# Reordering the feed-forward turns of a routed transformer layer: transposes ahead, squares behind

## The edit

On TensorE, y of the second batch is transposed between W1's products and W2's products of the first. The rows' work is split: first both batches' rows are transposed, the first into bank 0 and the second into bank 4, then the second `ranks` run, then logits and back-transposes of both batches. On ScalarE the squares of both batches move from the head of the turn to behind the first copy of transposed y; both modulations come before the first tanh. The waits are changed to go with the banks.

```
--- before.py
+++ after.py
@@ -265,6 +265,8 @@
 
             return [(b, n), (b + 1, n + 1)]
 
+        ROW_BANKS = (0, 4)
+
         pairs = [pair_of(2 * k, 2 * (k % 2)) for k in range(NPAIR)]
 
         def all_turns(eng, turn, entered=False):
@@ -801,20 +803,28 @@
                                           scale=rstd_g[:, c_:c_ + 1])
                 last.then_inc(s["xn_ready"], 1)
 
-            def routed(b, n, used):
+            def modulated(b, n, at_=4):
 
                 act.wait_ge(s["r_t"], b + 1)
-                act.activation(H2T[n % 2], bank(4, SEQ), ACT.Identity, bias=modT[:, 0, b:b + 1], scale=modT[:, 1, b:b + 1]
+                act.activation(H2T[n % 2], bank(at_, SEQ), ACT.Identity, bias=modT[:, 0, b:b + 1], scale=modT[:, 1, b:b + 1]
                                ).then_inc(s["r_tev"], 1)
+
+            def scored(b, n, used):
+
                 act.wait_ge(s["r_lg"], b + 1)
                 if not at(b, 0, 1, 2, 3):
                     act.wait_ge(s[f"scat{n}"], used * (16 * TPB * TOPK))
                 act.activation(th[n % 2][:, :, :].rearrange("p t e -> p (t e)"), bank(5, TPB * NE),
                                ACT.Tanh, scale=0.5).then_inc(s["r_th"], 1)
 
-            def copies(b, n):
+            def routed(b, n, used):
+
+                modulated(b, n)
+                scored(b, n, used)
+
+            def copies(b, n, at_=4):
                 act.wait_ge(s["r_bk"], b + 1)
-                act.activation(ROWS[n][:, :, :, 0:D], bank(4, SEQ).rearrange("p (t d) -> p t d", t=TPB).unsqueeze(2)
+                act.activation(ROWS[n][:, :, :, 0:D], bank(at_, SEQ).rearrange("p (t d) -> p t d", t=TPB).unsqueeze(2)
                                .to_broadcast([P, TPB, TOPK, D]), ACT.Copy)
                 act.activation(ROWS[n][:, :, :, D + 1], place_no[:, bass.ds(b * TPB * TOPK, TPB * TOPK)]
                                .rearrange("p (t k) -> p t k", t=TPB), ACT.Copy).then_inc(s["h2_copies"], 1)
@@ -822,20 +832,23 @@
             dust = [m[:, :, :].rearrange("p t d -> p (t d)") for m in (hsq, HB[0])]
 
             def turn(products, rows, places, nxt, k, used):
-                for b, n in products:
-                    y_squares(b, dust[n % 2])
                 for i, batch in enumerate(products):
                     m_evac(*batch)
-                    if i > 0 and not places:
+                    if i == 0:
+                        for b, n in products:
+                            y_squares(b, dust[n % 2])
+                    elif not places:
                         for row in rows:
                             normal(*row, k)
                     relu(*batch)
                 if places or not products:
                     for batch in rows:
                         normal(*batch, k)
-                for batch in rows:
-                    routed(*batch, used)
-                    copies(*batch)
+                for i, batch in enumerate(rows):
+                    modulated(*batch, ROW_BANKS[i])
+                for i, batch in enumerate(rows):
+                    scored(*batch, used)
+                    copies(*batch, ROW_BANKS[i])
             m_evac(0, 0)
             context(NB - 1, 1)
             relu(0, 0)
@@ -1074,6 +1087,8 @@
                 sequence(NB - 1 - left, left % 2 ^ 1, left=left)
             def m_transposes(b, n):
                 pe.wait_ge(s["y_ready"], b + 1)
+                if b % 2 == 0 and b >= 4:
+                    pe.wait_ge(s["h2_copies"], b - 3)
                 for t in range(TPB):
                     last = pe.transpose(bank(0, P, t * P), tok1(Y, b, t), ident[:, :])
                 last.then_inc(s["m_t"], 1)
@@ -1097,21 +1112,29 @@
                                          start=(ch == 0), stop=(ch == HID // P - 1))
                 last.then_inc(s["m_z"], 1)
 
-            def logits(b, n):
+            def row_transposes(b, n, copied, at_=4):
                 pe.wait_ge(s["xn_ready"], b + 1)
-                if not at(b, 0):
-                    pe.wait_ge(s["h2_copies"], b)
-                for t in range(TPB):
-                    last = pe.transpose(bank(4, P, t * P), XN[n % 2][:, t, :], ident[:, :])
+                if copied > 0:
+                    pe.wait_ge(s["h2_copies"], copied)
+                for t in range(TPB):
+                    last = pe.transpose(bank(at_, P, t * P), XN[n % 2][:, t, :], ident[:, :])
                 last.then_inc(s["r_t"], 1)
+
+            def scores(b, n, at_=4):
                 pe.wait_ge(s["r_tev"], b + 1)
+                if b > 0:
+                    pe.wait_ge(s["r_th"], b)
                 for t in range(TPB):
                     last = pe.matmul(bank(5, NE, t * NE), H2T[n % 2][:, t * P:(t + 1) * P], gateT[:, :],
                                      start=True, stop=True)
                 last.then_inc(s["r_lg"], 1)
                 for t in range(TPB):
-                    last = pe.transpose(bank(4, P, t * P), H2T[n % 2][:, t * P:(t + 1) * P], ident[:, :])
+                    last = pe.transpose(bank(at_, P, t * P), H2T[n % 2][:, t * P:(t + 1) * P], ident[:, :])
                 last.then_inc(s["r_bk"], 1)
+
+            def logits(b, n):
+                row_transposes(b, n, b)
+                scores(b, n)
 
             def count(at, left, right, start=False):
 
@@ -1136,18 +1159,23 @@
                 count(1, tri, OH[n % 2][:, 1, :, :]).then_inc(s["r_rank"], 1)
 
             def turn(products, rows, places, nxt, k, used):
-                for i in range(2):
-                    if products:
-                        m_transposes(*products[i])
-                    if places and i == 0:
-                        ranks(*places[0])
-                    if products:
-                        hidden(*products[i])
-                        mlp_out(*products[i])
+                if products:
+                    m_transposes(*products[0])
+                if places:
+                    ranks(*places[0])
+                if products:
+                    hidden(*products[0])
+                    m_transposes(*products[1])
+                    mlp_out(*products[0])
+                if products:
+                    hidden(*products[1])
+                    mlp_out(*products[1])
+                for i, (b, n) in enumerate(rows):
+                    row_transposes(b, n, b - 1, ROW_BANKS[i])
                 if places:
                     ranks(*places[1])
-                for batch in rows:
-                    logits(*batch)
+                for i, batch in enumerate(rows):
+                    scores(*batch, ROW_BANKS[i])
             pe.wait_ge(s["l_ready"], NB * UNITS + 1)
             m_transposes(0, 0)
             products(NB - 1, 1, 3)
```

## The program it belongs to

```
h = layernorm(x) * (1 + ca) + sa
y = attention(rms_norm(h) ...) @ Wo + h
z = relu(rms_norm(y, ln2_w) @ W1) @ W2          # W1: 128 x 512, W2: 512 x 128
x = x + ga * (z + y)
h = layernorm(x) * (1 + cb) + sb
scores = sigmoid(h @ gate_w.T)                  # 32 experts
topk_ids = top_k(scores + e_bias, 4)            # weights: scores, normalised to sum 1
x = x + gb * sum over the 4 of w * (silu(h @ w1[e]) * (h @ w3[e])) @ w2[e]
```

## Where the time went without the edit

| | |
|---|---|
| median of 3 runs | 669.89 us (669.55 to 672.78) |
| profiled execution | 676.49 us, span 674.7 us |
| TensorE matmuls busy | 487.9 us, 72% |
| VectorE, ScalarE, GpSimd busy | 430.2, 327.0, 388.1 us |
| scatters of rows on GpSimd (line 657) | 128, 123.9 us busy, 968 ns each |
| first scatter of batch 3 | 315.28 us, after a wait of 6.89 us for positions |
| last scatter ends | 458.0 us |
| W1 products of a turn's first batch, in the chain at 366.61 us | 3.79 us |
| granted TensorE clock, slices 18 to 25 of 40 (287 to 422 us) | 7, 8, 6, 7, 7, 8, 6, 6 tenths of full speed |

### Its profile

One profiled execution on the slowest core, in us unless ns is written; L12 is line 12 of the kernel. 1 busy time (PEld: TensorE's weight loads), 2 busy tenths in 40 slices (PEclk: granted clock), 3 DMA queues, 4 the chain that ended last, 5 costly groups with the idle time before them and its releaser, 6 DMA issues.

```text
span 674.7 us, 15740 instructions
## 1 busy us (share of the span) xinstructions
PE 487.9 (72%) x4460; PEld 378.7 (56%) x4461; DVE 430.2 (64%) x1404; ACT 327.0 (48%) x732; POOL 388.1 (58%) x620
## 2 busy tenths in 40 slices
PE   2558999999999886767766772414999999980067
PEld 0234666666666565556655662304899889980046
DVE  5786888888878847654676567720566666661028
ACT  1235888887888963544335333202666566430000
POOL 5564666666665311634677576771377777777700
PEclk9996999999999999978677866555999999995569
DMA  7997000000024033101111111154445454421188
GB/s 201 285 274 184 2 1 0 0 0 0 0 78 175 3 92 101 53 27 37 57 50 58 44 62 44 63 181 115 115 127 151 126 148 132 137 76 51 51 323 307
DMA packets 68852, 66.29 MB, mean 98 GB/s; under 512 B 8912, under 2 KB 60336, under 8 KB 68800
## 3 DMA queue, kind: packets, MB, share of 16 engines
q1 hardware_dynamic: 52096, 43.64, 22.2%
q0 software_dynamic: 8192, 17.84, 7.5%
q10 hardware_dynamic: 8512, 4.20, 2.1%
HBM read 40.86 MB, written 27.93 MB: 102 GB/s over the span
## 4 chain that ended last, share of the span: by engine, by line
PE 36%; issue 17%; DVE 15%; POOL 9%; ACT 7%; DMA 7%; DVEq 5%; SPq 3%; POOLq 1%; ACTq 0%
DVE L L1351 6%; PE PS L1084 6%; PE PS L1096 6%; PE PS L978 5%; POOL xs L657 5%; POOL ys L675 4%; PE PS L1001 3%; PE PS L953 3%; DVE yidx L1731 3%; ACT hid L793 2%; DMA dist_rep<-dist_row 2%; PE PS L1272 2%; DMA w2e<-in_w 2%; DVEq L333 2%; PE PS L981 2%
## 5 line engine op out<-in xcount | busy, mean ns | idle before, releaser
L657 POOL DMA_INDIRECT xs<-YQ,posi x128 | 123.9, 968 | 94.8 <-issue 63.6
L675 POOL DMA_INDIRECT ys<-YQ,yidx x128 | 122.6, 958 | 61.0 <-issue 33.9
L1351 DVE TENSOR_TENSOR L<-PS,BIAS 128x768 f32<-128x768 f32 x128 | 116.5, 951 | 25.2 <-PE PS L981 23.0
L723 ACT ACTIVATE PR<-L 128x768 f32<-128x768 f32 x128 | 105.9, 842 | 46.0 <-DVE L L1351 40.4
L1729 DVE SCALAR_TENSOR_TENSOR YQ<-PS,tag,YQ 128x128 f32 x160 | 56.1, 351 | 46.2 <-DVE yidx L1731 30.4
L1203 PE MATMUL PS<-BIAS,V 128*128 x320 | 64.7, 348 | 4.0 <-issue 2.0
L1203 PEld LDWEIGHTS PS<-BIAS,V 128*128 128x128 f32 x320 | 53.4, 197 | 11.1 <-issue 11.1
L978 PE MATMUL PS<-YQ 32*128 32x256 f32 x512 | 47.3, 439 | 16.2 <-DVE L L1351 14.9
L1096 PE MATMUL PS<-w2s,hid 128*128 128x128 f32 x256 | 39.6, 318 | 15.7 <-ACT hid L793 15.7
L1084 PE MATMUL PS<-RAW,w1s 128*128 128x256 f32 x128 | 40.7, 473 | 12.6 <-ACT RAW L789 12.6
L1096 PEld LDWEIGHTS PS<-w2s,hid 128*128 128x128 f32 x256 | 36.3, 226 | 22.8 <-ACT hid L793 22.8
(11 more groups left out here) (275 smaller groups left out, 1121.2 us busy)
## 6 DMA issues: line engine op xcount, KB each, us to landing
PR<-xs SPq DMA_DIRECT2D x160, 72.0 KB
BIAS<-ys SPq DMA_DIRECT2D x12, 512.0 KB, 8.4
modb<-mod_rows SPq DMA_DIRECT2D x1, 4096.0 KB, 14.0
dist_rep<-dist_row SPq DMA_DIRECT2D x4, 768.0 KB, 8.1
xs<-pad_row SPq DMA_DIRECT2D x33, 72.0 KB, 13.2
xs<-pad_row SPq DMA_DIRECT2D x1, 2304.0 KB, 18.4
X<-in_x ACTq DMA_DIRECT2D x4, 512.0 KB, 6.4
BIAS<-dist_rep SPq DMA_DIRECT2D x4, 512.0 KB, 8.6
```

The costliest lines, as they stand in the source:

```text
L657: pool.indirect_dma_start(out=xs, out_offset=bass.IndirectOffsetOnAxis(ap=posi[j][:, t * TOPK + k:t * TOPK + k + 1], axis=0), in_=ROWS[j][ ...
L675: pool.indirect_dma_start(out=ys, out_offset=bass.IndirectOffsetOnAxis(ap=yidx[:, n:n + 1], axis=0), in_=YQ[:, n * D:(n + 1) * D], in_offs ...
L723: act.activation(PR[u % 4][:, :], L[u % 2][:, :], ACT.Exp).then_inc(s["exp_done"], 1)
L1351: return dve.tensor_tensor(L[u % 2][:, :].rearrange("p (j w) -> p j w", j=2), PS[:, at:at + 2, 0:HW], BIAS[:, u, :].rearrange("p (j w) -> ...
```

## Forecast, written ahead of the run

GpSimd's scatters, 20.2 us a pair, were to become the limit. Vanished waits of 11.05 us plus batch 3's start 5.3 us earlier gave 16.3 us, less one or two for low clock: predicted 655.0 us, range 651.0 to 662.0.

## Measured

New time over old: 0.9744, so faster.

The changed kernel took 655.75 us (median of 10 runs, 654.16 to 658.17) against 673.36 us (10 runs) for the kernel before on the same chips: a ratio of 0.9744, interval 0.9716 to 0.9773; the medians lie 17.6 us apart. The profiled execution took 656.41 us, with a span of 654.6 us.

The account below looks back on a forecast made before the run.

Parts of the forecast that it names:

- The cap: Feed-forward turns: TensorE and ScalarE's turn falls from 23.7 to 19.4 us, below GpSimd's 20.2 us per pair; the rest is lost.
- Four waits, 11.05 us: GpSimd behind batch 3's start: waits for positions of 3.75, 1.00, 3.75 and 3.75 us vanish, 11.05 us beyond ordinary gaps.
- Batch 3's start, 5.3 us: GpSimd's first scatter of batch 3, at 315.28 us before: its positions come 5.3 us earlier, 4.1 plus 1.2.
- 4.1 us for one whole turn: Ahead of batch 3's scatters: one whole shortened turn brings batch 3's positions 4.1 us earlier.
- 1.2 us within the next turn: Next turn, up to batch 3's positions: 1.15 (squares) and 0.90 (y transposes), less 0.84 for row transposes ahead of second ranks.
- The rows' stage, 5.2 us in place of 7.5: From ranks to squares: 7.49 us becomes about 5.2, as a 1.02 us copy runs while TensorE scores the other batch.
- A turn of 19.4 us: TensorE and ScalarE's chain for two batches: squares, second y transposes and rows' stage save some 4.3 us, from 23.7 us.
- one or two microseconds off its gain for a low clock: Taken off the 16.3 us sum for turns with TensorE's clock granted low; W1 products took 3.79 or 2.01 us.
- The way to the other side: Feed-forward turns: clock stays low through the second half too, adding 1.8 us twice and more; turns 24 us or longer, 673 us.

## Afterwards

### Why the prediction was right

The main cause: GpSimd's scatters into DRAM, eight for a batch, set the end of the feed-forward turns, and the reordering gains by the waits that it takes from GpSimd and not by the length of a turn. The forecast was 655.0 us (651.0 to 662.0); measured were 655.75 us, 0.9744 times the kernel before.

That the two numbers lie within 1 us is in part luck. The forecast took 14.9 us off 669.89 us, the median of three runs; over ten runs the kernel before took 673.36 us, and the gain was 17.6 us. A base 3.5 us too low and a gain 2.7 us too small nearly cancel. What was right is the mechanism, and of its two terms the larger one.

**The cap.** The forecast held that a pair of batches costs GpSimd 20.2 us, that a turn would fall below this, and that the rest would be thrown away. A turn fell from 23.7 to 16.2 us. Over the four turns between batch 3's first scatter and the last wait for positions that would be 30 us; yet the stretch from batch 3's first scatter to the last one of all shrank by 10.61 us only, and the one from the very first scatter by 18.0 us (190.09 to 172.08), near the 16.3 that the forecast had added up from 11.05 us of GpSimd's waits and an earlier start of batch 3 by 5.3 us. That GpSimd is the limit was shown by giving it more to do: 0.9 us more for each batch lengthened the stretch from batch 3 to the last scatter by 10.80 us in the changed kernel, twelve times the added time, and by 2.2 us in the kernel before, where it fell into waits. That a turn has time to spare was shown by putting the squares back at its head: 1.15 us in each turn, 0.11 us in that stretch. The median rose by 1.6 us, which is within the noise.

The Trainium skill, "Perfetto Trace Analysis", section "DMA Instruction — SWDGE (GPSIMD)", says that such a record ends when the last descriptor is generated and not when the data has moved. The trace agrees: the last scatter's record starts at 436.91 us and is 0.96 us long, and from the same start the chain of waits has 2.27 us of DMA. With a DMA share of 0.16 to 0.18 in the turns it is GpSimd's own pitch of 1.26 us for a scatter that is full, not the DMA engines.

**Four waits, 11.05 us.** The forecast had GpSimd's four waits for positions behind batch 3's start vanish. Right. From batch 3's first scatter to the last the time fell by 10.61 us (141.79 to 131.18), and in every other kernel that keeps a part of the change, without added work, it took 130.45 to 131.03 us.

**Batch 3's start, 5.3 us.** Too small: 7.4 us (48.30 to 40.90 behind the first scatter; 7.0 in a second profile). The forecast had two terms. The first, 4.1 us for one whole turn, measured 4.9: from W1's products of batch 4 to those of batch 6 the time fell from 19.32 to 14.42 us, with these products at 2.0 us in both kernels. The second, 1.2 us within the next turn, measured 3.4: from W1's products of batch 6 to batch 3's positions it fell from 16.28 to 12.89 us. (The 0.9 us by which 4.9 and 3.4 exceed 7.4 lie ahead of batch 4's products.) In that next turn TensorE's clock was at its lower level before the change and at its higher one after it. Its first batch's W1 and W2 products, before:

```profile
298.00 3.78 PE L1084 MATMUL PS<-RAW,w1s 128*128 128x256 f32 x8 [1.57 <-ACT RAW L789]
302.90 3.78 PE L1096 MATMUL PS<-w2s,hid 128*128 128x128 f32 x16 [1.11 <-ACT hid L793]
```

and after:

```profile
291.83 1.99 PE L1099 MATMUL PS<-RAW,w1s 128*128 128x256 f32 x8
294.93 2.05 PE L1111 MATMUL PS<-w2s,hid 128*128 128x128 f32 x16 [0.90 <-ACT hid L795]
```

These are 3.5 us for which the forecast had no term. How much of them reached the positions is not shown: in the second profile the same W1 products took 3.02 us and the positions came only 0.2 us later, and in the first one the rows' transposes behind the products had to wait for VectorE's and ScalarE's layer norm (0.22 us at 302.32 us).

**The rows' stage, 5.2 us in place of 7.5.** This term was mis-sized. With only that stage changed a turn took 20.25 us in place of 23.7, with W1's and W2's products of its first batch as slow as before (3.78 us each), so in such a turn the stage gives 3.45 us and not 2.3. Before, the second batch's transposes, logits and back-transposes followed the first batch's copy in the chain, with 0.42, 1.06 and 0.49 us, the last two at TensorE's lower clock; after, its logits (0.60 us) and back-transposes (0.41) run wholly under the first batch's copy of 1.02 us, so that the second copy starts 1.1 us after the first (289.25 and 290.38 us in the changed kernel).

**A turn of 19.4 us.** Measured 16.2. The stage's 3.45 in place of 2.3 explains 1.1 us; 23.7 less 1.15, 0.90 and 3.45 is 18.2. The other 2.0 us are the balance of two things that the forecast had no term for. TensorE's products are 2.5 us shorter: W2's of a turn's first batch took 2.05 us in place of 3.78, which is the clock, and W1's 3.29 and 1.74 in place of 3.79 and 2.01. And 0.5 us go back, since the counts at the turn's head now wait for VectorE, which is busy for 14.2 of the 16.2 us. The forecast had even taken one or two microseconds off its gain for a low clock. The error cost nothing behind batch 3, since both 19.4 and 16.2 lie below 20.2.

**Is the clock the gain after all?** Not from batch 3 on. With only the rows' stage changed the granted clock in those turns was 0.75, near the 0.72 of most turns before the change, and the stretch from batch 3 to the last scatter took 130.45 us, no more than with the whole change (131.18). The turns that the higher clock shortens there lie below the cap already. Ahead of batch 3, where the rows above show 3.5 us less of products, it may be part of the gain; of the 18.0 us this concerns at most the 7.4, and no kernel was run that separates it.

**The parts don't add up.** The rows' stage alone took 15.1 us off the stretch from first to last scatter, the squares and y transposes without it 13.9 us, both 18.0 us. From batch 3 on either half reaches the cap by itself (130.45 and 130.80 us).

**The way to the other side**, a clock that stays low and turns of 24 us, didn't occur: even at 0.75 a turn with the rows' stage alone took 20.25 us.

The profiles themselves differ by 20.1 us in span. Of this 2.15 us lie ahead of the first scatter, in code whose order the change leaves alone; a second profile of the changed kernel has its first scatter 3.8 us later than the first profile. Such a difference belongs to the execution; it can't be put down to the change.

### What to carry to other kernels

When two lanes run side by side, take each lane's time for one period first (here 23.7 and 20.2 us). A change to the slower lane is worth at most the other lane's waits plus what it brings forward the other lane's start; what lies beyond is lost, and halves of such a change don't add up. To show which lane is the limit, add a small known piece of work to one lane in the kernel before and after: the lane whose additions come back one for one is the limit.

### What the runs showed of the hardware

An indirect scatter of 128 rows took 0.96 us on GpSimd and the next began 0.30 us later, 1.26 us apart, over a hundred times in a row; behind a plain GpSimd operation the gap was 0.17 us and the scatter 1.02 us. A GpSimd scaled copy of 128x256 float32 elements took 0.88 us, less than the 1.3 us estimated from the other form's 0.65 us for half as many.

A reordered chain gained a second time through TensorE's clock, which the durations before did not show. In the kernel before, the granted clock over most turns was 0.72, and W2's products of the first batch took 3.78 us. With only the rows' stage changed it was 0.75, and they still took 3.78. With the second batch's y transposes also moved ahead of W2's products it was 0.90, and they took 2.05 us (changed kernel with the squares put back, turns of 17.1 us). The whole change had 0.89 in its turns of 16.2 us. W1's products ahead of them stayed slow in these turns (3.3 to 3.5 us): the clock rose in the middle of a turn, earlier than before.
